# A transformer layer on one core: a new order of work on GpSimd, and four buffers of probabilities in place of three

### What is the reference?

```python
# x: (32, 512, 256); 8 heads of 32; low-rank q, k, v with biases
def attn(x):
    xh = x.reshape(b, s, 8, 32)
    q, k, v = (lowrank(xh, U, V, bias) for each)      # x V^T, then U^T, + bias
    attn = softmax(einsum('bqhd,bkhd->bhqk', q, k) / sqrt(32))
    return einsum('bhqk,bkhd->bqhd', attn, v).reshape(b, s, 256)

def ffn(x):                                           # int weights times 1/127
    return (silu(x @ wg.T) * (x @ wu.T)) @ wd.T       # hidden size 768

x = layernorm(x + attn(x))
x = layernorm(x + ffn(x))
```

### What does the change do?

The ring of three key tiles becomes four buffers, one for each k, and ScalarE's waits are set to that. On POOL, pair 0 of a key tile is added at the end of the block that makes it, and pair 1 at the start of the next block; before, both pairs were added in the next block. The bias goes from the end of block 1 to block 0, the residual stands behind one addition (pair 1) as it did behind pair 0, and the special place of the last split between the two pairs is gone.

```diff
-LAG_BIAS = 17
+LAG_BIAS = 16
-        probs = sb("probs", [P, RING, GH, SEQ])
+        probs = sb("probs", [P, T, GH, SEQ])
...
                         if i == 6:
-                            if b := at(s, i, LAG_BIAS - 3):
+                            if b := at(s, i, LAG_BIAS - 2):
                                 load_r(b)
...
                 u = b.u(g)
                 pool.wait_ge(exp_done, u * (GH * T) + k * GH + 2 * pair + 2)
                 heads = slice(2 * pair, 2 * pair + 2)
-                here = (2 * b.r + g) * 4 + k
                 total = tile_sum[:, heads, :]
                 if k == 1:
                     wait(pool, sum_ready, u)
-                    nc.gpsimd.tensor_tensor(total, probs[:, (here - 1) % RING, heads, :], probs[:, here % RING, heads, :],
+                    nc.gpsimd.tensor_tensor(total, probs[:, 0, heads, :], probs[:, 1, heads, :],
                                             ALU.add).then_inc(add_done, 1)
                 else:
                     pool.wait_ge(add_done, u * (2 * (T - 1)) + 2 * (k - 2) + pair + 1)
-                    nc.gpsimd.tensor_tensor(total, total, probs[:, here % RING, heads, :],
+                    nc.gpsimd.tensor_tensor(total, total, probs[:, k, heads, :],
                                             ALU.add).then_inc(add_done, 1)
...
                 for i in range(BLOCKS):
-                    e, ei = at(s, i, LAG_EXP + 1), (i - LAG_EXP - 1) % BLOCKS
-                    adds = e and ei % 4 > 0
                     t = (i - LAG_LO) % BLOCKS
-                    splits = t < HT and (h := at(s, i, LAG_LO))
-                    if adds:
-                        add_tiles(e, ei // 4, ei % 4, 0)
+                    if (i - 1) % 4 > 0 and (b := at(s, i, LAG_EXP + 1)):
+                        add_tiles(b, (i - LAG_EXP - 1) % BLOCKS // 4, (i - 1) % 4, 1)
+                    if i == 0 and (b := at(s, i, LAG_BIAS)):
+                        add_bias(b)
                     if i == 4 and (b := at(s, i, LAG_RESID)):
                         add_residual(b)
-                    if splits and t == HT - 1:
-                        split_hidden(h, t)
-                    if adds:
-                        add_tiles(e, ei // 4, ei % 4, 1)
-                    if splits and t < HT - 1:
-                        split_hidden(h, t)
-                    if i == 1 and (b := at(s, i, LAG_BIAS)):
-                        add_bias(b)
+                    if t < HT and (b := at(s, i, LAG_LO)):
+                        split_hidden(b, t)
+                    if i % 4 > 0 and (b := at(s, i, LAG_EXP)):
+                        add_tiles(b, i // 4, i % 4, 0)
                     if i == 5 and (b := at(s, i, LAG_STAT)):
                         inverse_deviation(b, 0)
...
                     last = mm(ps_pv[BLK * j:BLK * (j + 1), 0, :], x_v[:, k, h * DH:(h + 1) * DH],
-                              probs[:, here % RING, j, :], start=(k == 0), stop=(k == T - 1))
+                              probs[:, k, j, :], start=(k == 0), stop=(k == T - 1))
...
                 if j == 0:
-                    wait(act, pv_done, u * T + k - 2)
+                    wait(act, pv_done, u * T + k - 3)
                 if j % 2 == 0:
-                    wait(act, add_done, u * (2 * (T - 1)) + (2 * k - 2 * (T - 1) if k < 3 else 0) + j // 2 + 1)
-                nc.scalar.activation(probs[:, here % RING, j, :], ps_st[:, j % 2, :], ACT.Exp).then_inc(exp_done, 1)
+                    wait(act, add_done, (u - 1) * (2 * (T - 1)) + 2 * (max(k, 1) - 1) + j // 2 + 1)
+                nc.scalar.activation(probs[:, k, j, :], ps_st[:, j % 2, :], ACT.Exp).then_inc(exp_done, 1)
```

More of the change, by code:

```diff
@@ L150, in build @@
         mid_sb = small("mid_sb", [BLK, H, DH + 1])
-        assert at_byte <= RING * GH * tile_bytes
+        assert at_byte <= T * GH * tile_bytes
         k_stack = sb("k_stack", [P, RING * GH, SEQ], F32R)
```

### What does the profiler show before the change?

How to read it: one execution, slowest core, us unless ns; L and a number is a source line. 1 busy time by engine, 2 the same in 40 slices (tenths; PEclk the granted TensorE clock), 3 DMA queues, 4 the chain that set the end, 5 groups by cost and what they waited for, 6 DMA issues and landing times.

```text
span 1773.7 us, 31624 instructions
## 1 busy us (share of the span) xinstructions
PE 1675.9 (94%) x9512; PEld 1090.9 (62%) x9512; DVE 1256.5 (71%) x2422; ACT 1117.8 (63%) x2122; POOL 1397.3 (79%) x903
## 2 busy tenths in 40 slices
PE   5778999999999999999999999999999999999986
PEld 4434666666666666666666666666666666666654
DVE  4665777777777777777777777777777777777643
ACT  0345676666666666666676666667666666766643
POOL 0256988888898888889888888988888889888883
PEclk9889999999999999999999999999999999999999
DMA  4554455455545544554554455455445545544200
GB/s 109 96 102 96 87 121 94 98 105 110 110 95 116 106 93 97 110 113 96 112 114 88 95 113 112 93 113 120 83 98 118 108 98 104 121 89 96 64 25 24
DMA packets 117116, 174.81 MB, mean 99 GB/s; under 512 B 18240, under 2 KB 54720, under 8 KB 116928
## 3 DMA queue, kind: packets, MB, share of 16 engines
q1 hardware_dynamic: 116928, 172.62, 47.3%
HBM read 53.02 MB, written 16.78 MB: 39 GB/s over the span
## 4 chain that ended last, share of the span: by engine, by line
PE 56%; issue 16%; POOL 12%; ACT 7%; DVE 6%; DMA 1%; SPq 1%; POOLq 0%; DVEq 0%; ACTq 0%
PE ps_f L696 10%; PE ps_st L621 9%; PE ps_f L710 9%; PE ps_s L600 8%; PE ps_pv L636 8%; POOL tile_sum L417 4%; POOL x L429 4%; PE ps_m L647 4%; ACT probs L816 3%; POOL hid_lo L447 3%; PE ps_m L678 2%; DVE row_neg L997 2%; ACT x L835 1%; PE ps_m L667 1%; DVE hid L1054 1%
## 5 line engine op out<-in xcount | busy, mean ns | idle before, releaser
L997 DVE TENSOR_REDUCE row_neg<-ps_s 128x1 f32<-128x512 f32 x1024 | 693.4, 683 | 302.5 <-PE ps_s L600 295.4
L816 ACT ACTIVATE probs<-ps_st 128x512 f32<-128x512 f32 x1024 | 601.1, 599 | 300.5 <-PE ps_st L621 253.6
L417 POOL TENSOR_TENSOR tile_sum<-tile_sum,probs 128x1024 f32<-128x1024 f32 x256 | 608.4, 2394 | 4.6 <-ACT probs L816 4.6
L621 PE MATMUL ps_st<-g_stack,k_stack 100*128 100x512 f32 x1024 | 451.2, 441 | 2.6 <-issue 2.3
L600 PE MATMUL ps_s<-k_stack,g_stack 98*128 98x512 f32 x1024 | 415.7, 407 | 29.0 <-DMA g_stack<-c_rows 12.1
L696 PE MATMUL ps_f<-x_t,gu_hi 128*128 128x512 f32 x1536 | 423.0, 398 | 5.9 <-DVE tanh_g L1044 3.8
L413 POOL TENSOR_TENSOR tile_sum<-probs 128x1024 f32<-128x1024 f32 x128 | 303.9, 2396 | 102.1 <-ACT probs L816 72.3
L696 PEld LDWEIGHTS ps_f<-x_t,gu_hi 128*128 128x128 f32 x1536 | 287.3, 189 | 81.3 <-DVE tanh_g L1044 6.7
L621 PEld LDWEIGHTS ps_st<-g_stack,k_stack 100*128 100x128 f32 x1024 | 194.9, 190 | 193.4 <-issue 137.3
L636 PE MATMUL ps_pv<-probs,x_v 128*32 128x512 f32 x2048 | 277.1, 613 | 0.0
L447 POOL TENSOR_TENSOR hid_lo<-hid,hid_hi 128x512 fp32r<-128x512 f32 x192 | 246.0, 1288 | 23.0 <-ACT hid_hi L857 23.0
(11 more groups left out here) (113 smaller groups left out, 1622.3 us busy)
## 6 DMA issues: line engine op xcount, KB each, us to landing
k_stack<-xt SPq DMA_DIRECT2D x256, 128.0 KB, 2.5
g_stack<-gt_hi SPq DMA_DIRECT2D x128, 256.0 KB
x_a<-in_L_attn_x SPq DMA_DIRECT2D x32, 512.0 KB, 7.7
k_stack<-xt SPq DMA_DIRECT2D x256, 64.0 KB, 2.1
g_stack<-gt_lo SPq DMA_DIRECT2D x64, 256.0 KB
x_v<-in_L_attn_x SPq DMA_DIRECT2D x64, 256.0 KB, 6.1
x_r<-in_L_attn_x SPq DMA_DIRECT2D x32, 512.0 KB, 6.9
out_x<-x SPq DMA_DIRECT2D x32, 512.0 KB, 2.6
```

What stands on the lines that cost most here:

```text
L417: nc.gpsimd.tensor_tensor(total, total, probs[:, here % RING, heads, :], ALU.add).then_inc(add_done, 1)
L621: mm(ps_st[:, j % 2, :], k_stack[0:ROWS, slot, k * P:(k + 1) * P], g_stack[0:ROWS, slot, :], start=True, stop=True).then_inc(st_ready, 1)
L816: nc.scalar.activation(probs[:, here % RING, j, :], ps_st[:, j % 2, :], ACT.Exp).then_inc(exp_done, 1)
L997: v.tensor_reduce(row_neg[:, g, j, q:q + 1], ps_s[:, q % 2, :], AX.X, ALU.max, negate=True).then_inc(max_done, 1)
```

### How long did it take before?

| | us |
|---|---|
| median of 3 runs (lowest, highest) | 1777.04 (1775.51, 1777.14) |
| the profiled execution, its own time | 1775.5 |
| its span in the profile | 1773.7 |
| PE busy | 1675.9 (94%) |
| PE weight loads busy | 1090.9 (62%) |
| POOL busy | 1397.3 (79%) |
| DVE (VectorE) busy | 1256.5 (71%) |
| ACT busy | 1117.8 (63%) |

### What happened to the run time?

Slower: a run takes 6.1% more time than it did.

The kernel became slower: 1885.79 us (median of four runs, 1883.48 to 1886.56) against 1777.09 us of the kernel before, a ratio of 1.061 (95% interval 1.059 to 1.063). The forecast was 1835 us with a range up to 1850.

A forecast was written before the change was run, and what follows sets the result against it. The prediction took TensorE to bound the kernel in its steady part. A late hid_lo costs 2.0 us in 29 of the 32 batches, 58 us, nothing counted in the drain: 1777 + 58 = 1835 us, range 1808 to 1850.

The forecast's parts named there:

- more buffers and earlier additions save nothing by themselves: Steady part: a fuller ring of probabilities and earlier additions save nothing; only when POOL hands TensorE something awaited counts.
- about a sixth of POOL's time free: Steady part: POOL has about a sixth of its time free, while TensorE is busy 98.5 of 100 us.
- the hand-over of hid_lo in block 7: Second half of the down projection: hid_lo has no slack and ends near 988.3, not 986.28; about 2.0 us lost a batch.
- comes a POOL addition earlier: Residual addition on POOL: claimed to come one POOL addition earlier, ending VectorE's waits for it.
- the way to the other side: Ahead of the sums matmul: earlier residual might close TensorE's 0.63 us wait, saving 18 us, about 1759 us; faster 0.07.

### Why the prediction missed the size

**The main cause of the slowdown, by 109 us:** POOL works through its list in order, and the new order puts one addition of 2.4 us more ahead of each of two results that others wait for: the residual in block 4 (1.65 us a batch) and hid_lo of the last split, the low half of the hidden layer, in block 7 (1.96 us a batch). The first addition of each group of heads now also stands ahead of the inverse deviation and has to wait for the sums matmul, the one that reads tile_sum, of the same block. 30 batches make 30 x 3.61 = 108 us. With the residual and that split each moved one addition earlier, and all else of the change kept, the kernel took 1776.5 us, the time of before.

**Right: more buffers and earlier additions save nothing by themselves.** The prediction said that TensorE sets the pace and that only late hand-overs count. With the four buffers and POOL's old order the kernel took 1776.4 us, a ratio of 1.000 (0.999 to 1.001), and with the whole change but both hand-overs in time 1776.5 us. It called about a sixth of POOL's time free; the 100 us that it read show 13.5 us, nearer a seventh, and nothing in the sum uses it.

**Right: the hand-over of hid_lo in block 7.** The prediction saw that the down projection started 0.10 us after hid_lo ended, summed POOL's work from the sums matmul of block 5 on, 13.7 us, and got a loss of 2.0 us a batch. Measured: 1.96 us. In the trace after, POOL runs those instructions without a gap from 975.58 to 989.11, 13.5 us, and the matmul starts at 989.16.

**Wrong: the residual "comes a POOL addition earlier".** This is the step that failed. In the forecast's sum the residual stood at nothing, and the prediction held that the new order brings it forward. The runs showed a loss of 46 to 50 us there. The prediction worked out the wait for the sums matmul for block 5 and gave no such working for block 1, where the same line of code sets the same wait. In block 1, too, POOL stood idle until that matmul ended (8.01 us) and only then began the first addition. From there the residual had six additions ahead of it; before, it had five behind the inverse deviation. It started 19.48 us after the sums matmul of block 1 (967.47 less 947.99), before 17.78 us (966.60 less 948.82), so 1.70 us later and not 2.4 us earlier. VectorE keeps the moments of the norm in line with the row maxima; it waited 2.53 us for the residual where it had waited 0.81, and the score matmul behind it waited for VectorE. TensorE's stretch from the sums matmul of block 1 to that of block 5 grew by 1.65 us, 30 x 1.65 = 50 us, which is about the difference between the forecast of 1835 us and the 1886 us measured. With only the last split moved one addition earlier, this loss stood alone: 1822.2 us, 46 above before.

Nor does the order alone bring the residual forward. With a second tile_sum, which takes that wait away, five additions stood between the inverse deviation and the residual, as before, and the residual started 18.62 us after the sums matmul (941.62 less 923.00), still 0.84 us later than before.

**Wrong: what an early residual would be worth.** As the way to the other side, the prediction held that VectorE, once it no longer waits for the residual, might close TensorE's wait of 0.63 us ahead of the sums matmul. With the residual and the last split both moved one addition earlier, VectorE's waits for the residual were down from 18.5 to 0.2 us in 1,200 us, and the wait ahead of the sums matmul was there as before, 0.64 us after 0.63:

```profile
975.24 1.06 PE L642 MATMUL ps_m<-tile_sum,sum_into 128*32 128x512 f32 x8 [0.64 <-ACT c_rows L791]
```

The chain that ends in it starts from another place, ScalarE's gt_hi in block 5: VectorE's waits for that rose from 13.7 to 29.2 us in the same 1,200 us.

**How much is the wait and how much the order.** With a second tile_sum, so that the first addition no longer waits for the sums matmul, the new order took 1828.1 us: 58 of the 109 us come from that wait. The rest is the order. In the batch that was read, one more addition stands ahead of the last split (1.16 us), and the first split of a batch, which now comes one addition too soon, stands 0.85 us waiting for ScalarE and holds up the residual behind it (0.81 us). That run had the three buffers of before; no wait of ScalarE for POOL's additions shows in it.

**How far TensorE's busy time tells.** Matmul busy time rose from 1675.9 to 1698.8 us with the same 9512 matmuls while the kernel lost 6%. The Trainium skill, page "Perfetto Trace Analysis", section "Identifying the Most-Contended Engine", calls matmul busy time a bad measure of how near a kernel is to its limit, because matmuls are pipelined; these numbers agree. What told the loss was the distance between two fixed matmuls of a batch, 51.31 against 54.92 us in the batches read and 51.49 against 55.14 us as the mean of 28.

### What carries over to other kernels?

On an engine that works in order, list the results that others wait for and count what stands ahead of each; to fill an engine's idle time with early work is of use only if that work can start in the idle time, and here it waited for a matmul that ended less than 1 us before the idle time did (949.88 and 950.69 us in the kernel before). When a wait is found that a moved instruction brings along, look for every place where the same line of code runs, not only the one that was being read. Measure a batch between fixed marks on the engine that sets the pace: the stretch that grew names the hand-over.

### What did the runs show of the hardware?

With the residual moved one addition earlier and the last split left late, TensorE stood idle for about 1.8 us once a batch, and in 20 of 28 batches it was then granted half its clock, 0.50 of 2.4 GHz, for most of the work behind the gap: the matmuls that took 2.30 us at full clock took 3.90 us. With the whole change the idle time ahead of the same matmul was 1.80 us as well, and the clock fell in 4 of 28 batches. Where that idle time was 1.00 us (with the second tile_sum) or where there was none (with the last split moved earlier, with both moved, and in the kernel before), the clock stayed at 1.00 in all 28 batches. The Trainium skill, page "TensorE: Matmul & The Clock Gate", section "Part 1: The HAM clock gate", describes a gate with these two levels that follows how busy TensorE has been; the half level of 0.50 agrees. What made the clock fall in some batches and not in others, behind the same gap, is open: no run here separates it. The 16 falls more, of 1.6 us each, are 26 us; they made the move of the residual worth 21 us where 50 were expected.
